# Eight tiles of 25 fetched by one-hot matmuls instead of seven, 17 gathered instead of 18, in the second layer of a graph network kernel

## The chip, the cores and the metric

The kernel runs on one core of a Trainium2 chip. The metric is device time in microseconds. TensorE (PE), VectorE (DVE), ScalarE (ACT), GpSimd (POOL) and SyncE (SP) each run their own instruction list and wait for one another by semaphores. PEld is the weight load in front of a matmul. The matrix engine has two clock levels here, 1.2 and 2.4 GHz; the trace gives the granted clock as a share of the higher one.

## The reference

A graph has 12,500 nodes with 16 features and 400,000 edges, sorted by target `dst`. Two layers each add an edge-dependent message to the nodes. The change lies in the second:

```
h = max(layernorm(x), 0)
ew = (edge_attr_16 @ W_e + b_e).reshape(E, 16, 16)
msg = einsum('ei,eio->eo', h[src], ew)
summed = segment_sum(msg, dst);  cnt = segment_sum(1, dst)
x = x + summed / max(cnt, 1) + bias
```

The kernel must fetch, for each edge, the row `h[src]`, weigh it with the edge's 16 attributes, and sum over the edges that end in the same node.

## The kernel before

The edges are cut into 3125 tiles of 128. Twenty-five tiles make a turn, five turns a block; there are 25 blocks, thus 125 turns. In the program each block but the first and last is one pass of a loop on each engine. In the profiled execution the second layer's turns fill the stretch from about 3350 us to 6211 us.

In a turn the rows `h[src]` of the 25 tiles come in two ways into the buffer `feats`, which exists once:

- **Gathered tiles.** POOL issues one indirect DMA for each tile (L581), which reads 128 rows of 16 numbers from the table `h_rows` in HBM. `GATHERED` lists them in three groups of six. Group k of a turn may be issued once `used` says that the sums of the same tiles of the turn before are done.
- **Fetched tiles.** PE multiplies one-hot matrices with a table of all nodes in on-chip memory (`fetch_rows`, L1652). A tile takes 13 matmuls, one for each block of the table. `FETCHED` lists them in four groups, called F0 to F3 here, of two, two, two and one tiles. They go into two PSUM banks in turn. For this, DVE first makes the one-hots by comparing the ids with `p_hi` (`match_rows`, L1289), in two halves called M0 (four tiles, 13 instructions 512 wide) and M1 (three tiles, 13 instructions 384 wide). After each F, DVE masks and reduces its result (`take_rows`, L1301 and L1306), called T0 to T3 here.

With the rows there, PE computes for each tile one matmul (`sum_tiles`, L1666), in four groups: S0 holds the fetched tiles, S1 to S3 the gathered ones. Its left operand is made by DVE (`make_left`, L1325, called L0 to L3, after the small L1314). ACT copies each turn's sums out of PSUM.

The order on each engine is written by hand in `near_block`. PE in a turn t, where F works for the turn after: F0, S0, S1, F1, S2, F2, F3, S3. In the first turn of a block (turn 0) the products of the block before are projected between F1 and S2 (L1673); in turn 1 they are spread over nodes (L1684) between F2 and F3. DVE in a turn: L0, L1, T0, T1, M0, L2, T2, T3, M1, L3, with the low id bits (`find_lo`, L1333 to L1337) between L1 and T0 in turn 4.

The waits that matter are these. F2 needs T0, F3 needs T1, and F0 of the turn that comes needs T2, since the bank must be empty. F0 also needs M0, and F2 needs M1. S0 needs T3 and L0. S1 to S3 need their gathers landed. T0 to T3 each need their F. L0 to L3 each need their S of the turn before. M0 needs F1, and M1 needs F3, since the one-hots exist once.

A second, general path (`far_tile`) computes both layers for graphs whose sources reach too far; a flag read at run time chooses it. The trace holds no instruction of it.

Of the kernel before, what the change touches and what calls it, by code (L numbers as in the profile page):

```python
# [7 lines left out]
P = 128  # L8
N_NODES, N_EDGES, F = 12500, 400000, 16
LO = P // F  # L10
# [14 lines left out]
WIN = 640  # L25
# [3 lines left out]
CHUNKS = -(-N_NODES // CHUNK)  # L29
GB = 4  # L30
COLS = GT * P
GATHERED = [range(0, 6), range(6, 12), range(12, 18)]
FETCHED = [range(18, 20), range(20, 22), range(22, 24), range(24, 25)]
FROM = FETCHED[0][0]
FT = TURN - FROM
TAKEN = [(FROM, TURN)] + [(r[0], r[-1] + 1) for r in GATHERED]
# [18 lines left out]
BT = 5  # L55
# [58 lines left out]
def build(nc, x_in, src_in, dst_in, ea16_in, ea2_in, w0_in, we_in, be_in, bias_in, out):  # L114
    fp32, fp16, i32 = mybir.dt.float32, mybir.dt.float16, mybir.dt.int32
# [5 lines left out]
    with ctx:  # L121
        def sb(name, shape, dt):
            return ctx.enter_context(nc.sbuf_tensor(name, shape, dt))
# [53 lines left out]
        g = sb("g", [P, TURN * ZC], fp32)  # L177
        g_flat = g[:, :]
        g16 = g_flat.bitcast(fp16)
        late = sb("late", [P, 8064], fp32)  # L180
        space = sb("space", [P, SPAN], fp32)

        h_tab = (w_bd[:, :, :].bitcast(fp16).rearrange("p l r -> p (l r)")[:, 0:PARTS * BLOCKS * P]
                 .rearrange("p (c l q f) -> p c l q f", c=BLOCKS, l=LO, q=PARTS))
        acc_sb = sq[:, :, :].rearrange("p b c -> p (b c)")
        tile_base2 = acc_sb[0:1, 0:BTILES * 2].bitcast(i32).rearrange("p (t a) -> p t a", a=2)
        oh_chunk = acc_sb[:, 0:2 * CHUNK].rearrange("p (a c) -> p a c", a=2)
        def place(flat, at, n, dt):
            end = at[0] + (n + 1) // 2 if dt == fp16 else at[0] + n
# [4 lines left out]
        at = [0]  # L194
# [4 lines left out]
        at = [0]  # L199
# [9 lines left out]
        at = [0]  # L209
# [20 lines left out]
        src_hi16 = place(late, at, P, fp16)  # L230
        at = [0]
        ohT = place(g_flat, at, BLOCKS * FT * P, fp16).rearrange("p (c e) -> p c e", c=BLOCKS)
        oh_node = place(g_flat, at, WIN + LO, fp32)
        at = [0]
        left = place(late, at, TURN * ND, fp32).rearrange("p (t n d) -> p t n d", n=NEAR, d=D1)
        s_kept_of = place(late, at, BTILES * D1, fp32).rearrange("p (t f) -> p t f", f=D1)
# [571 lines left out]
        def _(dve):  # L808
# [611 lines left out]
            with dve.Else():  # L1420
                count[0] = shared
                far_layer()
                between_layers()
                with dve.Fori(0, NBLOCKS) as b:
                    for t in range(BT):
                        dve.wait_ge(rows_here, b * (16 * BT) + (16 * t + 16))
                        for k in range(4):
                            dve.wait_ge(attrs_here[k], b * (16 * BT) + (16 * t + 16))
                        dve.sem_inc(left_made, 4)
                        dve.sem_inc(matched, 2)  # L1430
                        with dve.Fori(0, TURN) as j:
                            far_tile(b * BTILES + (j + t * TURN), 1)
                dve.wait_ge(f_added, 2 * TILES * CHUNKS + FREE)
                dve.sem_inc(acc_copied, 1)
                finish_nodes(BLOCKS)
# [321 lines left out]
```

## Time and profile before

| what | value |
|---|---|
| median of 3 runs | 6251.99 us (6249.98 to 6252.18) |
| the profiled execution, its time | 6254.28 us |
| its span, first to last instruction | 6252.6 us |
| PE busy | 5258.8 us, 84% |
| DVE busy | 5154.6 us, 82% |
| POOL busy | 3341.7 us, 53% |
| ACT busy | 2098.5 us, 34% |
| mean granted clock of TensorE | 0.890 |

Busy shares are averages over two layers with different work. The layer that the change touches lies in the second part of the span; what an engine's share means there has to be read from rows of that stretch. A gather's 0.94 us on POOL is the time of issuing it, and its landing comes later. "issue" as a releaser means that the profile shows nothing that the engine waited for.

### The profile page before, as it was taken

The page shows a single profiled execution, that of the slowest core. Times are in us where ns is not written, and L with a number is a line of the kernel's source. Part 1 is how long each engine was busy: PE and PEld are TensorE (multiplying, and loading weights), DVE is VectorE, ACT ScalarE, POOL GpSimd, SP SyncE. Part 2 cuts the span into 40 slices and gives each one's busy share as a digit, 9 for nine tenths or more (in the row PEclk, how much of TensorE's full clock was granted, in tenths as well). Part 3 has the DMA queues.
Part 4 walks back from the last instruction along what each step waited for, and adds up shares of the span by engine and source line. Part 5 has one row for each costly group of instructions (what it writes and reads, how often), then busy time and mean ns, then how long its engine had stood idle before and what let it go on. Part 6 is the DMA issues. An engine that isn't in the chain of part 4 may idle for free.

```text
span 6252.6 us, 172677 instructions
## 1 busy us (share of the span) xinstructions
PE 5258.8 (84%) x48276; PEld 4169.5 (67%) x48276; DVE 5154.6 (82%) x14310; ACT 2098.5 (34%) x3908; POOL 3341.7 (53%) x4417
## 2 busy tenths in 40 slices
PE   4687888788878887888787899898998998999997
PEld 3465666566656665666565777777777777777776
DVE  6798999899989998999997777777777777777775
ACT  4566666666666666666651000000000000000000
POOL 1333333333333333333323777777777777777775
PEclk8798999999989998999998888898898888988987
DMA  3322222222222222222211222212122222122221
GB/s 110 53 45 49 47 47 45 49 47 46 46 49 46 46 46 48 46 46 46 47 29 23 27 27 27 27 25 29 25 27 28 27 27 27 25 29 25 27 28 20
DMA packets 880499, 239.74 MB, mean 38 GB/s; under 512 B 769371, under 2 KB 856034, under 8 KB 879362
## 3 DMA queue, kind: packets, MB, share of 16 engines
q0 software_dynamic: 142800, 131.36, 12.9%
q1 hardware_dynamic: 736562, 94.65, 9.7%
q8 instruction: 538, 8.81, 0.6%
q14 instruction: 599, 4.91, 0.3%
HBM read 208.64 MB, written 16.95 MB: 36 GB/s over the span
## 4 chain that ended last, share of the span: by engine, by line
PE 42%; DVE 26%; issue 16%; POOL 7%; ACT 4%; DVEq 2%; SPq 1%; DMA 1%; ACTq 0%; POOLq 0%
PE acc L1652 15%; PE acc L1534 10%; DVE space L1048 8%; POOL late L581 7%; PE acc L1666 6%; DVE space L1040 4%; PE ps_o L1673 3%; PE ps_s L1684 3%; DVE space L1020 3%; DVE g L1289 2%; PE ps_s L1491 2%; DVE g L1026 1%; ACT g L655 1%; DVE late L1066 1%; PE ps_s L1520 1%
## 5 line engine op out<-in xcount | busy, mean ns | idle before, releaser
L581 POOL DMA_INDIRECT late<-h_rows,ids x2250 | 2150.7, 956 | 830.1 <-issue 655.7
L1534 PE MATMUL acc<-space 125*128 125x391 f16 (+46 forms) x15350 | 2066.9, 280 | 251.6 <-DVE space L1048 247.2
L1652 PE MATMUL acc<-w_bd,g 128*128 128x256 f16 x11375 | 1594.3, 308 | 187.1 <-DVE late L1306 80.3
L1534 PEld LDWEIGHTS acc<-space 125*128 125x128 f16 x15350 | 1229.5, 99 | 697.7 <-DVE space L1048 324.1
L566 POOL DMA_DIRECT2D late<-p_rows x1250 | 735.6, 588 | 1684.4 <-issue 1322.1
L1652 PEld LDWEIGHTS acc<-w_bd,g 128*128 128x128 f16 x11375 | 1249.0, 112 | 469.5 <-issue 129.6
L675 ACT CAST space<-ps_s 128x512 f16<-128x512 f32 x1875 | 954.6, 515 | 963.4 <-PE ps_s L1491 882.9
L1048 DVE TENSOR_SCALAR space<-iota_hi,late 125x772 f16<-125x772 f16 (+59 forms) x3200 | 992.5, 381 | 8.5 <-PE acc L1534 7.3
L1491 PE MATMUL ps_s<-g,space 128*128 128x128 f16 x6250 | 703.0, 231 | 242.6 <-DVE g L1026 161.2
L1289 DVE TENSOR_SCALAR g<-late,p_hi 128x384 f16<-128x384 f16 (+1 forms) x3250 | 899.5, 351 | 0.0
L1666 PE MATMUL acc<-late 128*119 128x17 f32 x6250 | 724.2, 259 | 116.9 <-DMA late<-h_rows,ids 113.8
L1666 PEld LDWEIGHTS acc<-late 128*119 128x119 f32 x6250 | 722.9, 193 | 137.8 <-issue 73.6
L745 ACT COPY late<-acc 119x425 f32<-119x425 f32 x125 | 64.2, 513 | 2204.1 <-PE acc L1666 2185.1
L1325 DVE TENSOR_TENSOR late<-ps_t,late 128x833 f32<-128x833 f32 x500 | 457.2, 925 | 298.2 <-PE acc L1666 292.5
L1040 DVE TENSOR_TENSOR space<-space,g 125x768 f16<-125x768 f16 (+1 forms) x1150 | 550.2, 520 | 158.5 <-ACT g L685 142.1
L1020 DVE TENSOR_TENSOR space<-g,late 128x640 f16<-128x640 f16 x1250 | 554.5, 485 | 87.5 <-issue 85.0
L1301 DVE SCALAR_TENSOR_TENSOR late<-acc,late 128x512 f32<-128x512 f32 x500 | 310.1, 620 | 339.3 <-PE acc L1652 333.3
L1491 PEld LDWEIGHTS ps_s<-g,space 128*128 128x128 f16 x6250 | 390.1, 100 | 263.3 <-issue 164.9
L559 POOL DMA_DIRECT2D space<-order_rows x625 | 431.6, 691 | 192.9 <-issue 118.4
L655 ACT COPY g<-late 128x640 f16<-128x640 f16 x627 | 455.7, 727 | 163.0 <-DVE space L1020 157.3
L1306 DVE TENSOR_REDUCE late<-late 128x32 f32<-128x512 f32 x500 | 451.8, 904 | 17.1
L665 ACT COPY space<-late 125x768 f16<-125x768 f16 (+1 forms) x575 | 450.9, 785 | 41.5 <-DVE space L1040 41.5
(153 smaller groups left out, 3611.6 us busy)
## 6 DMA issues: line engine op xcount, KB each, us to landing
space<-order_rows POOLq DMA_DIRECT2D x625, 160.0 KB, 3.4
late<-h_rows,ids POOLq DMA_INDIRECT x2250
late<-p_rows SPq DMA_DIRECT2D x1875, 8.0 KB, 1.9
late<-src_rows SPq DMA_DIRECT2D x125, 224.0 KB
late<-p_rows POOLq DMA_DIRECT2D x1250, 8.0 KB, 2.1
late<-in_edge_attr SPq DMA_DIRECT2D x375, 48.0 KB
p_rows<-g SPq DMA_DIRECT2D x26, 512.0 KB, 2.6
late<-in_edge_attr SPq DMA_DIRECT2D x125, 56.0 KB
```

The costliest lines, as they stand in the source:

```text
L566: nc.gpsimd.dma_start(p_near[:, s * GT + j, :], p_rows[ds(node, LO), :].rearrange("n (k c) -> (n k) c", c=PARTS * F)).then_inc(h_here[s], 16)
L581: nc.gpsimd.indirect_dma_start(out=feats[:, j, 0:F], out_offset=None, in_=h_rows, in_offset=bass.IndirectOffsetOnAxis(ap=ids[:, t, j:j + 1 ...
L655: nc.scalar.copy(wide8[:, THIRD[s], :, :].rearrange("p t (n k) -> p (t n) k", k=K), oh8[:, THIRD[t], s * GT:(s + 1) * GT, :].rearrange("p ...
L675: nc.scalar.copy(turned[:, x, 0:cols], ps_s[:, bank, 0:cols]).then_inc(ring_free, 1)
L1020: last = nc.vector.tensor_tensor(tnk[:, s, q, :, :].rearrange("p t (n k) -> p t n k", k=K), wide8[:, THIRD[s], :, :].rearrange("p t (n k) ...
L1040: last = nc.vector.tensor_tensor(lhs[tiles, ring, q, 0:size, :].rearrange("p t (l f) -> p t l f", f=F), wide_lo[tiles, ring, 0:size, :].re ...
L1048: nc.vector.tensor_scalar(oh_hi[tiles, r % OH_RING, 0:end - least], iota_hi[tiles, least:end], ends_of[tiles, 0, 0, r:r + 1], None, ALU.is ...
L1289: last = nc.vector.tensor_scalar(ohT[:, c, low * P:high * P], rows[:, low * P:high * P], p_hi[:, c:c + 1], None, ALU.is_equal)
L1491: last = nc.tensor.matmul(ps_s[:, bank, at:at + P], tnk[:, s, q, j, :], perm[:, s, j, :], start=True, stop=True)
L1534: last = nc.tensor.matmul(acc[:, bank, at:at + n], lhs[0:BTILES, g % KRING, q, r - KSTART[g], :], oh_hi[0:BTILES, r % OH_RING, off:off + n ...
L1652: last = nc.tensor.matmul(ps_f[m % 2][:, j * PARTS * P:(j + 1) * PARTS * P], ohT[:, c, at:at + P], h_tab[:, c, :, :, :].rearrange("p l q f ...
L1666: last = nc.tensor.matmul(s_acc[:, j, :], left[:, j, :, :].rearrange("p n d -> p (n d)"), feats[:, j, :], start=True, stop=True)
```

## The change

Tile 17 of each turn moves from the gathered to the fetched ones. `GATHERED` becomes groups of 6, 6 and 5, and `FETCHED` four groups of two. F3 now has two tiles and thus 26 matmuls, M1 compares four tiles, T3 masks and reduces two, S0 sums eight tiles and S3 five, and L0 and L3 make the left operands for eight and five. The id buffer, the row buffer and the masks grow with `FT` = 8, and so does the one-hot buffer, so that `oh_node` moves from the start of `g` to `acc_sb`, another on-chip buffer. In the general path the count of `left_made` is handed out in two parts, the last one after its load is there.

```
-GATHERED = [range(0, 6), range(6, 12), range(12, 18)]
-FETCHED = [range(18, 20), range(20, 22), range(22, 24), range(24, 25)]
+GATHERED = [range(0, 6), range(6, 12), range(12, 17)]
+FETCHED = [range(17, 19), range(19, 21), range(21, 23), range(23, 25)]
 FROM = FETCHED[0][0]
 FT = TURN - FROM
...
-        late = sb("late", [P, 8064], fp32)
+        late = sb("late", [P, 8192], fp32)
...
+        oh_node = acc_sb[:, 0:WIN + LO]
...
-        oh_node = place(g_flat, at, WIN + LO, fp32)
...
-                        for k in range(4):
+                        for k in range(3):
                             dve.wait_ge(attrs_here[k], b * (16 * BT) + (16 * t + 16))
-                        dve.sem_inc(left_made, 4)
+                        dve.sem_inc(left_made, 3)
                         dve.sem_inc(matched, 2)
+                        dve.wait_ge(attrs_here[3], b * (16 * BT) + (16 * t + 16))
+                        dve.sem_inc(left_made, 1)
```

On POOL, in each turn, the third group of gathers (L581, into `feats`, a part of `late`) now has one fewer:

```order
 L581 DMA late<-h_rows,ids 128x16 x6
 L578 REGISTER_ALU
-L581 DMA late<-h_rows,ids 128x16 x6
+L581 DMA late<-h_rows,ids 128x16 x5
 L576 REGISTER_ALU
 L578 REGISTER_ALU
```

The first two groups are as they were. On PE, a turn inside the loop, before, from S1 over F1, S2, F2 and F3 to S3 (`acc` holds the sums and the fetched rows, `w_bd` the node table, `g` the one-hots):

```order
L1666 MATMUL acc<-late 119x17 x6
L1652 MATMUL acc<-w_bd,g 128x256 x26
L1659 REGISTER_ALU
L1666 MATMUL acc<-late 119x17 x6
L1647 REGISTER_ALU
L1652 MATMUL acc<-w_bd,g 128x256 x26
L1648 REGISTER_ALU
L1652 MATMUL acc<-w_bd,g 128x256 x13
L1666 MATMUL acc<-late 119x17 x6
```

and the same place now, where the lines stand two lower in the file:

```order
L1668 MATMUL acc<-late 119x17 x6
L1654 MATMUL acc<-w_bd,g 128x256 x26
L1661 REGISTER_ALU
L1668 MATMUL acc<-late 119x17 x6
L1649 REGISTER_ALU
L1654 MATMUL acc<-w_bd,g 128x256 x26
L1650 REGISTER_ALU
L1654 MATMUL acc<-w_bd,g 128x256 x26
L1666 REGISTER_ALU
L1668 MATMUL acc<-late 119x17 x5
```

Only F3 has grown, from 13 to 26 matmuls, and S3 has lost one. On DVE, the same turn from M0 over L2, T2, T3 and M1 to L3, before:

```order
L1289 TENSOR_SCALAR g<-late,p_hi 128x512 x13
L1325 TENSOR_TENSOR late<-ps_t,late 128x714
L1301 SCALAR_TENSOR_TENSOR late<-acc,late 128x512
L1306 TENSOR_REDUCE late<-late 128x2x16
L1300 REGISTER_ALU
L1301 SCALAR_TENSOR_TENSOR late<-acc,late 128x256
L1306 TENSOR_REDUCE late<-late 128x16
L1289 TENSOR_SCALAR g<-late,p_hi 128x384 x13
L1325 TENSOR_TENSOR late<-ps_t,late 128x714
```

and now:

```order
L1289 TENSOR_SCALAR g<-late,p_hi 128x512 x13
L1325 TENSOR_TENSOR late<-ps_t,late 128x714
L1301 SCALAR_TENSOR_TENSOR late<-acc,late 128x512
L1306 TENSOR_REDUCE late<-late 128x2x16
L1300 REGISTER_ALU
L1301 SCALAR_TENSOR_TENSOR late<-acc,late 128x512
L1306 TENSOR_REDUCE late<-late 128x2x16
L1289 TENSOR_SCALAR g<-late,p_hi 128x512 x13
L1325 TENSOR_TENSOR late<-ps_t,late 128x595
```

The order is the same; T3's two instructions and M1's thirteen are wider, and L3 is narrower.

## Rows read from the trace of the kernel before

**Rows 1.** Groups by line, POOL, 4000 to 6000 us: count, busy, mean, idle before.

```profile
L581 POOL DMA_INDIRECT late<-h_rows,ids x1582 | 1512.1, 956 | 488.4 <-issue 460.9 <-PE acc L1666 27.5
```

**Rows 2.** Waits of PE, 4000 to 6000 us: total, times, longest.

```profile
PE acc L1666 <- DMA late<-h_rows,ids: 65.6, 44, 3.3
```

**Rows 3.** Timeline of PE, turn 3 of a block: start, length, what, count, idle before.

```profile
4803.43 4.68 PE L1652 MATMUL acc<-w_bd,g 128*128 128x256 f16 x26 [1.60 <-DVE late L1306]
4807.94 2.79 PE L1666 MATMUL acc<-late 128*119 128x17 f32 x26
4810.57 4.67 PE L1652 MATMUL acc<-w_bd,g 128*128 128x256 f16 x26
4815.08 1.32 PE L1666 MATMUL acc<-late 128*119 128x17 f32 x12
4816.25 4.42 PE L1652 MATMUL acc<-w_bd,g 128*128 128x256 f16 x39
4820.50 1.33 PE L1666 MATMUL acc<-late 128*119 128x17 f32 x12
...
4823.63 4.68 PE L1652 MATMUL acc<-w_bd,g 128*128 128x256 f16 x26 [1.80 <-DVE late L1306]
```

**Rows 4.** Timeline of DVE, the same turn.

```profile
4803.40 0.42 DVE L1301 SCALAR_TENSOR_TENSOR late<-acc,late 128x256 f32<-128x256 f32 x1
4803.86 0.58 DVE L1306 TENSOR_REDUCE late<-late 128x16 f32<-128x256 f32 x1
4804.36 3.06 DVE L1289 TENSOR_SCALAR g<-late,p_hi 128x384 f16<-128x384 f16 x13
...
4809.61 2.05 DVE L1325 TENSOR_TENSOR late<-ps_t,late 128x833 f32<-128x833 f32 x2 [0.89 <-PE acc L1666]
...
4815.36 0.69 DVE L1301 SCALAR_TENSOR_TENSOR late<-acc,late 128x512 f32<-128x512 f32 x1 [2.06 <-PE acc L1652]
...
4817.02 4.10 DVE L1289 TENSOR_SCALAR g<-late,p_hi 128x512 f16<-128x512 f16 x13
...
4822.57 1.01 DVE L1306 TENSOR_REDUCE late<-late 128x32 f32<-128x512 f32 x1
```

**Rows 5.** Timeline of PE, marks of two blocks.

```profile
4842.22 1.40 PE L1666 MATMUL acc<-late 128*119 128x17 f32 x12 [1.35 <-DVE late L1325]
4846.10 1.67 PE L1652 MATMUL acc<-w_bd,g 128*128 128x256 f16 x7 [2.48 <-issue]
...
4859.70 7.53 PE L1673 MATMUL ps_o<-wb,late 119*125 119x119 f32 x34
...
5087.83 7.52 PE L1673 MATMUL ps_o<-wb,late 119*125 119x119 f32 x34
...
5115.87 7.72 PE L1684 MATMUL ps_s<-g,late 125*17 125x320 f32 x28
5123.52 1.59 PE L1652 MATMUL acc<-w_bd,g 128*128 128x256 f16 x13
...
5144.75 4.68 PE L1652 MATMUL acc<-w_bd,g 128*128 128x256 f16 x26 [1.90 <-DVE late L1306]
```

**Rows 6.** Timeline of PE, the two ends of the layer.

```profile
3377.17 4.76 PE L1652 MATMUL acc<-w_bd,g 128*128 128x256 f16 x26 [5.37 <-DVE g L1289]
...
3493.69 6.66 PE L1673 MATMUL ps_o<-wb,late 119*125 119x119 f32 x30
...
6111.77 3.40 PE L1673 MATMUL ps_o<-wb,late 119*125 119x119 f32 x15
...
6208.34 2.55 PE L1666 MATMUL acc<-late 128*119 128x17 f32 x12 [4.98 <-DMA late<-h_rows,ids]
```

**Rows 7.** PE busy and granted clock of one stretch: stretch, length, busy, clock, DMA, GB/s.

```profile
4823.60:4828.10 4.50, 4.47 (x26) 0.62 0.14 12
```

**Rows 8.** Timeline of PE, a fetch behind a short pause.

```profile
3582.93 1.39 PE L1666 MATMUL acc<-late 128*119 128x17 f32 x12 [0.43 <-DMA late<-h_rows,ids]
3584.18 4.42 PE L1652 MATMUL acc<-w_bd,g 128*128 128x256 f16 x39
```

## Prediction

> **What bounds the kernel now.** The page's shares (PE 84%, DVE 82%, POOL 53%) mix two layers, so I first read the groups of the second layer alone. POOL issues 1582 gathers in 2000 us; their 1512.1 us and the 488.4 us in front of them make 2000.5 us, so POOL has no free time at all [rows 1]. One gather costs 1.2645 us. Eighteen make a turn of 22.76 us, ninety a block of 113.8 us. The blocks confirm it: from the first projection to the last, 23 blocks on, pass 6111.77 - 3493.69 = 2618.1 us, 113.83 us each [rows 6]. POOL sets the pace.
>
> The waits of PE show how far the others are behind. PE waited 65.6 us in this stretch for gathers to land [rows 2], 3.7 us a block. So the chain of PE and DVE is only a few microseconds shorter than POOL's, and what matters is what this chain takes by itself once it has more to do. I put it together from turns without such a wait, in the timeline.
>
> *Turn 3*, F0 to F0, took 20.20 us [rows 3]: F0 4.51, S0 and S1 2.63, F1 4.51, S2 1.17, F2 and F3 4.25, S3 and a pause 3.13. The pause of 1.80 us ends with T2 on DVE. DVE in turn paused 0.89 us for S0 and 2.06 us for F1 [rows 4]. So the loop is F0, S0, S1, F1 on PE, then T1, M0, L2, T2 on DVE (8.2 us from 4815.36 to 4823.58), then F0 again.
>
> *The block*, again from starts and without waits for gathers [rows 5]: projection to spreading 28.04 us; spreading to the end of F3 9.07 (7.65 plus 13 matmuls of 0.109); from there to turn 3's F0 19.81; turn 3 20.20; turn 4 22.47 less the wait of 1.35 in front of S3, which I put down to gathers, so 21.12; F0 to projection 13.60. The sum is 111.8 us, against POOL's 113.8.
>
> **The change part by part.**
>
> *One gather fewer.* POOL's turn falls by 1.2645 to 21.50 us, its block to 107.5 us [rows 1]. If POOL went on setting the pace, 125 turns would give 158 us. It may run ahead only by a fraction of a turn, since group k waits for the sums of its tiles. With the turns laid out below it falls behind by at most some 5 us in turns 2 to 4 and catches up in turns 0 and 1. A group of six takes 7.6 us to issue and has a turn of 19 us or more from its old sums to its new ones, so even if the landing takes some 3 us (an estimate) 8 us are free. I therefore expect next to no wait for gathers.
>
> *Thirteen matmuls more in F3.* 39 matmuls take 4.25 us at the full clock [rows 3], so 0.109 us each and 1.42 us a turn. In turns 0, 1 and 4 nothing hides them: PE itself is the late one there (projection, spreading, and the 2.48 us plus the broken F0 at the loop's return). In turns 2 and 3 they lie in the pause of 1.8 to 1.9 us in front of F0. S0 gets one tile (0.20 us) and S3 loses it.
>
> *DVE.* T3 goes from 0.42 + 0.58 to 0.69 + 1.01 us, so +0.7; M1 from 3.06 towards M0's 4.10, so +1.0 [rows 4]; L0 grows and L3 shrinks by 119 columns each, no change. Together +1.7 us a turn, all before T0. In turn 3, T0 used to be ready 12.0 - 0.89 - 2.06 = 9.05 us after T2; now 10.75 us. With F1's end at 11.6 (F0 4.5, sums 2.6, F1 4.5) this stayed under cover before. It no longer does if F0 is quick.
>
> *The clock of F0.* This is the unknown price. 26 matmuls take 2.83 us at the full clock and took 4.5 us here, with a granted clock of 0.62 over them, thus part at 1.2 and part at 2.4 GHz [rows 7]. Ahead lay S3 and a pause, 3.1 us without a fetch. With F3 longer, the pause shrinks to about 1 us, and S3 and pause to 2.0 us. Behind S2 with a pause of 0.43 us, 1.8 us together, F2 and F3 ran at 4.42 us, the full clock [rows 8]. So the bounds of F0 are 2.83 and 4.5 us; 2.0 lies nearer 1.8 than 3.1, and I take 2.83.
>
> *The new block.* Turn 3: DVE is bound, 10.75 + 8.2 = 19.0 us; PE needs 2.83 + 2.83 + 4.51 + 1.17 + 5.67 + 0.98 = 18.0 and pauses 1.0, as assumed. Turn 2, from F3's end: 19.8 as before, the pause taking the addition. Turn 4: 21.12 + 1.42 - 1.67 (F0's clock) + 0.4 (F2 waits for T0, later by the low id bits) = 21.3. Projection to spreading: 29.46. Spreading to F3's end: 10.49. F0 to projection: 13.60 + 0.20 = 13.8. The sum is 113.8 us. What POOL gives up, the chain of PE and DVE takes: it now has POOL's old length.
>
> *The ends.* In the first layer-2 turns DVE makes wider one-hots (M1 +1.0) and a wider T3 (+0.7) before PE starts: +1.6 us. Block 0 has neither projection nor spreading and was POOL's, 116.5 us from 3377.17 to the projection [rows 6]; now 4 x 19.0 + 21.3 + 13.8 = 111.1, so -5.4. The last block's final turn has no fetch and waits for gathers alone, 4.98 us before S3 [rows 6]; POOL arrives there earlier and with a shorter group. Its bounds are 1.3 (one gather) and 13 us (the waits gone); I take 8.
>
> *Other edits.* The longer `late`, the moved `oh_node` and the larger loads of ids (a turn ahead of use) cost nothing: the loads have a whole turn, and if they came late, M0 would wait. The wait in the general path isn't executed here.
>
> *Sum*, against the profiled execution's 6254.3 us: 1.6 - 5.4 - 8 + 23 x 0 = -11.8. I add 0.2 us a block, 5 us, since DVE without pauses passes each of its own delays on. That gives 6247.5 for a profiled execution, which stands 2.3 us above the median: **6245 us**, a change of -0.1%. A measurement of this kernel can tell about 0.2%, 12.5 us, from no change.
>
> **The rivals.**
>
> *F0 stays slow.* Were the clock still low in F0 of turns 3 and 4, turn 3 would be 4.5 + 2.83 + 4.51 + 0.28 + 8.2 = 20.3 us (+1.3) and turn 4 22.4 (+1.1). With 24 such blocks +58 us: 6303, **slower**. It decides at the stretch without a fetch ahead of F0: the rows show it full behind 1.8 us and low behind 3.1 us, and mine is 2.0 us. For it speaks that F1 behind S0 and S1, 2.63 us without a pause, ran at 4.51 us too [rows 3], and these sums become longer; against it, rows 8.
>
> *The clock comes up.* PE gets 13 dense matmuls a turn more and fewer idle gaps. F1 costs 1.67 us above its full-clock price each time. If it ran full in turns 0, 1 and at the block's start, the chain would lose up to 3 x 1.67 = 5 us a block (in turns 2 to 4 DVE hides it): 6245 - 24 x 5 = 6125, **faster**; half of it gives 6185. Against it: what lies in front of F1 is the same sums, one tile longer. The Trainium skill, "TensorE: Matmul & The Clock Gate", section "What's actually happening", says that the default state is throttled and activity releases the throttle; by that rule the denser turns would make this rival the likely one. The trace leaves it open: the low stretch comes back in each turn beside a PE that is busy before and behind it [rows 3].
>
> *POOL stays the bound.* All 158 us, 6094 us. It needs a chain of PE and DVE under 107.5 us a block, which even before the additions was 111.8. Only with most fetches at the full clock.
>
> *The chain gets further delays,* with the forecast's clock: DVE has no pause left in turns 2 and 3, and each late F comes back in the turn behind. One microsecond a block gives 6269.
>
> **How the numbers follow.** The forecast, 6245 give or take 15: 0.42, of it 0.14 faster, 0.25 same, 0.03 slower. F0 slow, 6303: 0.18, all slower. Clock up in part or whole, 6125 to 6225: 0.22, of it 0.18 faster, 0.04 same. POOL the bound: 0.02, faster. Further delays, 6255 to 6290: 0.16, of it 0.07 same, 0.09 slower. Together faster 0.34, same 0.36, slower 0.30. The range of 8 in 10 reaches from 6180, which leaves the stronger half of the clock's gain out, to 6305, which takes in the slow F0. The forecast's own range is 6230 to 6260.
>
> **What would show it.** In the profile after: POOL's gathers with idle time of several microseconds in front of the groups, ended by PE's sums, and PE's wait for gathers near zero; the distance between projections near 113.8 us; turn 3 near 19.0 us with F0 at 3.0 us and a pause near 1 us ended by L1308; F3's 13 added matmuls at 1.42 us in turns 0 and 1. A block of 116 us with F0 at 4.7 us would be the first rival, one of 110 us with F1 at 3.0 us the second. The forecast would be wrong if PE still waited for gathers, or if the first layer's time moved.

## The result: 6154.6 us, 1.5% faster, and the profile after

The changed kernel takes 6154.6 us (median of 4, 6150.93 to 6165.35) beside 6250.98 us of the kernel before (6246.57 to 6252.18). The ratio is 0.9848, 95% interval 0.9836 to 0.9861. The forecast was 6245 us, its range 6180 to 6305: the kernel is faster where no change was forecast, and lies below the range. The profiled execution took 6157.95 us with a span of 6156.3, 96.3 us less than before.

The page and two views of the stretch from 4000 to 6000 us in the kernel after: the groups of POOL (count, busy, mean, idle before), and the waits of PE (total, times, longest).

```profile
PE 5259.2 (85%) x49901; PEld 4231.4 (69%) x49901; DVE 5345.0 (87%) x14310; ACT 2099.3 (34%) x3908; POOL 3191.7 (52%) x4292
...
L581 POOL DMA_INDIRECT late<-h_rows,ids x1548 | 1465.9, 947 | 536.0 <-issue 437.3 <-PE acc L1668 98.7
...
PE acc L1654 <- DVE late L1306: 111.9, 102, 2.3
PE acc L1654 <- issue: 10.9, 5, 2.4
```

POOL now waits for PE's sums: 98.7 us, where it was 27.5 [rows 1]. PE's 65.6 us of waiting for gathers [rows 2] are gone, the list has no such line. What is left is the wait for DVE's takes. DVE is 190 us busier, 5345.0 against 5154.6, and PE is exactly as busy as before (5259.2 against 5258.8), although it does 125 x 13 = 1625 matmuls more. That last line deserves attention: 1625 matmuls at the full clock are 177 us, and somewhere PE got them back.

The timeline of PE after (start, length, what, count, idle before): the two projections that stand 23 blocks apart; turn 3 of one block; the return to turn 0; and the marks of turns 0 and 1 of the block ahead.

```profile
3489.74 7.53 PE L1675 MATMUL ps_o<-wb,late 119*125 119x119 f32 x34
...
5475.18 7.52 PE L1675 MATMUL ps_o<-wb,late 119*125 119x119 f32 x34
...
5496.03 3.00 PE L1654 MATMUL acc<-w_bd,g 128*128 128x256 f16 x26
...
5500.99 3.00 PE L1654 MATMUL acc<-w_bd,g 128*128 128x256 f16 x26 [0.80 <-DVE late L1306]
5503.92 7.72 PE L1686 MATMUL ps_s<-sq,late 125*17 125x320 f32 x28
...
5514.42 1.12 PE L1668 MATMUL acc<-late 128*119 128x17 f32 x10
...
5534.13 3.01 PE L1654 MATMUL acc<-w_bd,g 128*128 128x256 f16 x26 [1.27 <-DVE late L1306]
5536.98 3.04 PE L1668 MATMUL acc<-late 128*119 128x17 f32 x28
5539.86 4.61 PE L1654 MATMUL acc<-w_bd,g 128*128 128x256 f16 x26
5544.31 1.33 PE L1668 MATMUL acc<-late 128*119 128x17 f32 x12
5545.48 5.84 PE L1654 MATMUL acc<-w_bd,g 128*128 128x256 f16 x52
...
5552.86 3.01 PE L1654 MATMUL acc<-w_bd,g 128*128 128x256 f16 x26 [0.59 <-DVE late L1306]
...
5573.63 4.68 PE L1654 MATMUL acc<-w_bd,g 128*128 128x256 f16 x26 [2.27 <-DVE late L1306]
...
6021.98 7.54 PE L1675 MATMUL ps_o<-wb,late 119*125 119x119 f32 x34
...
6106.56 2.56 PE L1668 MATMUL acc<-late 128*119 128x17 f32 x12 [2.35 <-DMA late<-h_rows,ids]
6112.76 2.15 PE L1668 MATMUL acc<-late 128*119 128x17 f32 x10 [3.65 <-DMA late<-h_rows,ids]
```

From 3489.74 to 6021.98 lie 23 blocks: 110.10 us each, against 113.83 before [rows 6]. The 96.3 us split into 4.0 ahead of the first projection, 23 x 3.73 = 85.8 in the blocks, and 6.5 behind (134.3 us from the last of these projections to the end, 140.8 before). So the blocks are what has to be explained. Two things in these rows differ from before. F0 at 5573.63, behind the return of PE's loop, is whole. Before, it broke after 7 matmuls at each of the 22 returns [rows 5], lay idle 1.0 to 2.2 us (1.3 on average) and went on. And F1 at 5496.03 takes 3.00 us.

For the second, I went through every block with all its groups on record (20 after, 23 before) and counted those in which a group of 26 matmuls took over 0.8 us more than its 3.0:

| group | before | after |
|---|---|---|
| F1 of turn 1 | 20 of 23 | 4 of 20 |
| F1 of turn 2 | 13 | 7 |
| F0 of turn 3 | 14 | 0 |
| F1 of turn 3 | 14 | 10 |
| F0 of turn 4 | 12 | 3 |
| F1 of turn 4 | 19 | 7 |
| F0 of turn 0 | 22 | 17 |
| F1 of turn 0 | 22 | 12 |

### The profile page after: what moved, and what is told of

It reads as the page before. It is cut to its first block, busy times and chain, and to the rows that moved or that the text cites. A ratio compares the mean times of both kernels' runs of the same rounds, so it can differ in the third digit from the quotient of the medians.

```text
span 6156.3 us, 175802 instructions
## 1 busy us (share of the span) xinstructions
PE 5259.2 (85%) x49901; PEld 4231.4 (69%) x49901; DVE 5345.0 (87%) x14310; ACT 2099.3 (34%) x3908; POOL 3191.7 (52%) x4292
## 4 chain that ended last, share of the span: by engine, by line
DVE 43%; PE 33%; issue 15%; ACT 4%; DVEq 2%; SPq 1%; POOL 1%; DMA 0%; ACTq 0%; POOLq 0%
PE acc L1536 10%; PE acc L1654 10%; DVE g L1289 9%; DVE space L1048 8%; DVE late L1306 4%; DVE space L1040 4%; DVE late L1301 3%; DVE late L1325 3%; PE ps_s L1686 3%; PE ps_o L1675 3%; DVE space L1020 3%; PE acc L1668 2%; PE ps_s L1493 2%; ACT g L655 1%; DVE g L1026 1%
## 5 line engine op out<-in xcount | busy, mean ns | idle before, releaser
L581 POOL DMA_INDIRECT late<-h_rows,ids x2125 | 2012.7, 947 | 870.9 <-issue 602.9
L1654 PE MATMUL acc<-w_bd,g 128*128 128x256 f16 x13000 | 1624.8, 288 | 197.1 <-DVE late L1306 150.0
L1654 PEld LDWEIGHTS acc<-w_bd,g 128*128 128x128 f16 x13000 | 1331.1, 105 | 431.2 <-DVE late L1306 112.4
L1289 DVE TENSOR_SCALAR g<-late,p_hi 128x512 f16<-128x512 f16 x3250 | 1005.5, 383 | 0.0
L1668 PEld LDWEIGHTS acc<-late 128*119 128x119 f32 x6250 | 691.1, 186 | 15.3 <-issue 9.8
L1668 PE MATMUL acc<-late 128*119 128x17 f32 x6250 | 688.8, 253 | 10.3 <-DMA late<-h_rows,ids 9.4
L1301 DVE SCALAR_TENSOR_TENSOR late<-acc,late 128x512 f32<-128x512 f32 x500 | 343.3, 687 | 264.5 <-PE acc L1654 256.8
L1325 DVE TENSOR_TENSOR late<-ps_t,late 128x952 f32<-128x952 f32 x500 | 452.7, 924 | 92.2 <-PE acc L1668 84.2
L1306 DVE TENSOR_REDUCE late<-late 128x32 f32<-128x512 f32 x500 | 506.3, 1013 | 17.1
```

What stands on the lines that cost most here:

```text
L581: nc.gpsimd.indirect_dma_start(out=feats[:, j, 0:F], out_offset=None, in_=h_rows, in_offset=bass.IndirectOffsetOnAxis(ap=ids[:, t, j:j + 1 ...
L1289: last = nc.vector.tensor_scalar(ohT[:, c, low * P:high * P], rows[:, low * P:high * P], p_hi[:, c:c + 1], None, ALU.is_equal)
L1306: nc.vector.tensor_reduce(feats[:, group[0]:group[0] + n, 0:F], part.rearrange("p (t x f) -> p t f x", t=n, f=F), AX.X, ALU.add).then_inc( ...
L1654: last = nc.tensor.matmul(ps_f[m % 2][:, j * PARTS * P:(j + 1) * PARTS * P], ohT[:, c, at:at + P], h_tab[:, c, :, :, :].rearrange("p l q f ...
L1668: last = nc.tensor.matmul(s_acc[:, j, :], left[:, j, :, :].rearrange("p n d -> p (n d)"), feats[:, j, :], start=True, stop=True)
```

## The experiments

Later runs are compared by their ratio to the kernel before on the same chip, and by the length of a block in their trace (first to twenty-fourth projection, divided by 23). These counts are taken from the program, as the profile numbers no instructions; the runs below bear them out. In before the second layer's loop begins at 138, in after at 38, because 13 more matmuls in each turn of the part ahead of the loop move it.

A block read from one trace is known to about 1 us: three executions of the kernel after gave 110.10, 109.24 and 109.95 us. Where it matters, the medians or ratios of the times are given beside it.

### Which part of the change gives the time

**A shift on PE alone.** Met waits move PE's second loop back to 138 in the kernel after, and the loop of the kernel before to 38.

```
             with pe.If(is_far == 0):
+                for _ in range(200):        # before, to 38: 312
+                    pe.wait_ge(far_ready, 1)
                 turn_sums_of_nodes()
```

> The changed kernel with 100 more wait instructions on PE ahead of the second layer (each passes at once), which brings the start of PE's loop to the same place in the instruction stream, modulo 256 instructions, as in the kernel before; the loop itself is untouched. Theory A, placement: in the kernel before, F0 at each return of the loop was broken into 7 and 19 matmuls with about 1.3 us of unexplained idle time between, and ran slow; in the changed kernel it is whole. If that is a matter of where the loop lies, F0 is broken again here and each of the 23 passes is 2 to 3 us longer: 6205 to 6225 us. Theory B, the denser work of PE alone brought the gain and the break vanished for another reason: 6150 to 6165 us, F0 whole.

> The kernel before with 156 more such instructions on PE ahead of the second layer, which puts its loop where the changed kernel has it. Theory A: the break in F0 at the loop's return goes and the chain of PE and DVE is 2 to 3 us a block shorter, but POOL with 18 gathers a turn sets the pace, so the time stays within 0.2% of 6251 us and PE's waits for gathers grow by 2 to 3 us a block. Rival: PE's chain sets the time in the kernel before as well: 6180 to 6205 us.

After with the loop at 138: 6225.77 us, at the upper edge of what was expected, ratio 0.9955 (0.9938 to 0.9971). Its timeline of PE, F0 of turn 0:

```profile
5509.54 1.14 PE L1654 MATMUL acc<-w_bd,g 128*128 128x256 f16 x7 [1.81 <-DVE late L1306]
5512.49 4.21 PE L1654 MATMUL acc<-w_bd,g 128*128 128x256 f16 x19 [1.81 <-issue]
...
5524.07 6.23 PE L1675 MATMUL ps_o<-wb,late 119*125 119x119 f32 x28
```

The break after 7 matmuls is back, at the same place as in before, and the block is 112.51 us; from F0 to the projection pass 14.53 us. Before with its loop at 38: 6264.12 us, ratio 1.0012 (1.0003 to 1.0022); no break, block 113.73. Its waits of PE, 4000 to 6000 us:

```profile
PE acc L1666 <- DMA late<-h_rows,ids: 158.6, 98, 3.5
```

There the healed F0 turned into waiting for gathers, 158.6 us instead of 65.6, thus 5.3 us more in each of the 17.6 blocks of the stretch, where 2 to 3 were expected. This shift does more than mend F0, as the section on the broken F0 shows. So the place of the loop is worth most of the gain once POOL no longer sets the pace, and nothing while it does.

**The gather alone, and the fetch alone.** The kernel before with tile 17 neither gathered nor fetched (its rows are left out of the output), and the kernel after with an 18th gather into a spare buffer.

```
-GATHERED = [range(0, 6), range(6, 12), range(12, 18)]
+GATHERED = [range(0, 6), range(6, 12), range(12, 17)]   # before; FETCHED stays
```

```
+                        if k == 2:                      # after
+                            nc.gpsimd.indirect_dma_start(out=spare[:, :], ..., in_=h_rows, ...
```

> The kernel before with 17 gathers a turn and nothing added: tile 17 is neither gathered nor fetched, its rows keep the value 1. So PE and DVE do exactly the work of the kernel before. By the prediction's block of 111.8 us without waits for gathers, the time is 24 x 2.0 + 12 us below, about 6190 us, with the broken F0 still there. If the clock comes up once PE no longer waits for gathers, 3 us a block less, about 6120 us. If POOL stays the bound: 6094 us.

> The changed kernel with an 18th gather a turn, into a buffer that nothing reads. PE and DVE do the work of the changed kernel, POOL that of the kernel before. If the whole gain comes from the gather that POOL was spared, the time is back at 6240 to 6255 us, with PE waiting for gathers some 3 to 4 us a block. If the gain comes from a clock raised by more matmuls or from the place of the loop, it stays below 6200 us.

17 gathers without the added work: 6137.01 us, ratio 0.9802 (0.9786 to 0.9818), block 109.55, F0 of turn 0 still broken (this loop begins at 138). None of the three expected times (6190, 6120, 6094 us) came: the chain of PE and DVE without added work is 109.55 us a block, not the forecast's 111.8. After with 18 gathers: 6239.63 us, ratio 0.997 (0.9959 to 0.9982), block 113.20, and gathers are waited for again. Its waits of PE, 4000 to 6000 us:

```profile
PE acc L1674 <- DMA late<-h_rows,ids: 34.2, 28, 2.7
```

At one place of the loop (138) the blocks thus read 113.83 before, 109.55 with the gather gone, 112.51 with the fetched tile added. The relief of POOL is worth 4.28 us a block, and the added work takes 2.96 of it back, not all of it as forecast. The medians say the same: 118.5 us gained without the added work, 29.8 us with it (7 of the difference are the waits of the shift), thus some 4.9 and 3.4 us a block.

### What brings F1's clock up

The 18th gather did not bring the low clock back (F1 of turn 1 low in 1 of 22), so POOL's relief is not its cause; with 17 gathers and nothing added it was low in 14 of 23. Two runs change the 13 matmuls and leave the work of DVE and POOL as it is. The first also has 260 met waits ahead of PE's loop, which keep its beginning at 38.

```
-                for j, tile in enumerate(FETCHED[m]):
+                for j, tile in enumerate(FETCHED[m][:1 if m == 3 and FEW[0] else 2]):         # after
+                for j, tile in enumerate(list(FETCHED[m]) * (2 if m == 3 else 1)):            # before
```

> The kernel after, but F3 fetches only its first tile (13 matmuls of 26 left out in every turn of the loop; the place of the loop among PE's instructions is kept). The output of those rows is then wrong; DVE and POOL do what they do in after. Taken at the full clock the 13 matmuls are 1.42 us a turn, and turns 0, 1 and 4 are set by PE: 4.3 us a block. Theory D (the denser PE of the change is what brings F1's clock up): F1 of turn 1 is low again in most blocks (over 12 of 22), F0 of turn 3 too, the block loses 4.3 and gets back 3 to 5 us: 109 to 111 us, time 6130 to 6170. Rival E (the clock comes up for another reason, the shorter group of gathers or DVE's turn): F1 of turn 1 stays at the full clock and the block falls to POOL's 107.5 us, time 6090 to 6110.

> The kernel before with the 13 matmuls of F3 issued twice (the second set computes the same rows again), 18 gathers as before; the loop of PE then stands where it stands in after and in the shifted kernel before. To be compared with that one (6264 us, F1 of turn 1 low in 18 of 21 blocks, waits for gathers 8.7 us a block). POOL sets the pace by both theories, so the time is 6255 to 6270 us and the block 113.8. Theory D: F1 of turn 1 runs at the full clock in most blocks, and the waits for gathers take up what the matmuls free or fall by the 1.42 us a turn that they add where PE is late. Rival E: F1 of turn 1 stays low in 15 or more of 22.

With the 13 left out of the kernel after: 6122.31 us, ratio 0.9768 (0.9752 to 0.9784). Its timeline of PE in turn 3, and two of its stretches (stretch, length, busy, granted clock, DMA, GB/s), which are F0 and F1:

```profile
5526.25 4.68 PE L1656 MATMUL acc<-w_bd,g 128*128 128x256 f16 x26 [2.04 <-DVE late L1306]
5530.76 2.99 PE L1670 MATMUL acc<-late 128*119 128x17 f32 x28
5533.60 4.67 PE L1656 MATMUL acc<-w_bd,g 128*128 128x256 f16 x26
5538.10 1.33 PE L1670 MATMUL acc<-late 128*119 128x17 f32 x12
5539.28 4.42 PE L1656 MATMUL acc<-w_bd,g 128*128 128x256 f16 x39
...
5526.25:5530.76 4.51, 4.51 (x26) 0.62 0.13 11
5533.60:5538.10 4.50, 4.50 (x28) 0.62 0.56 87
```

F0 and F1 run at 0.62 of the full clock, thus partly at 1.2 GHz. This holds for F1 of all turns and F0 of turns 3, 4 and 0, in 23 of 23 blocks. The granted clock is 0.890 to 0.903 over the six executions of this kernel, and 0.922 to 0.925 in after. In the other direction, the kernel before with its 13 matmuls issued twice took 6252.54 us, ratio 0.999 (0.998 to 0.9999), as POOL still sets the pace there. It is to be read beside the shifted kernel before, whose loop stands at the same place. First that one, F3 and F0 ahead of F1 in turn 1; then the one with 26 matmuls in F3:

```profile
5564.15 4.42 PE L1652 MATMUL acc<-w_bd,g 128*128 128x256 f16 x39
...
5569.58 3.00 PE L1652 MATMUL acc<-w_bd,g 128*128 128x256 f16 x26
5572.41 2.79 PE L1666 MATMUL acc<-late 128*119 128x17 f32 x26
5575.05 4.66 PE L1652 MATMUL acc<-w_bd,g 128*128 128x256 f16 x26
```

```profile
5539.78 5.84 PE L1653 MATMUL acc<-w_bd,g 128*128 128x256 f16 x52
...
5546.62 3.00 PE L1653 MATMUL acc<-w_bd,g 128*128 128x256 f16 x26
5549.46 2.79 PE L1667 MATMUL acc<-late 128*119 128x17 f32 x26
5552.09 3.00 PE L1653 MATMUL acc<-w_bd,g 128*128 128x256 f16 x26
```

The last line of each is the same F1 behind the same sums: 4.66 us behind a fetch of 39, 3.00 behind one of 52. Over all 23 blocks F1 of turns 1, 2 and 3 was low in 20, 8 and 15 there, and in 3, 0 and 0 here. For these turns the cause is shown in both directions: the added matmuls themselves keep the clock up. It does not hold everywhere. F1 of turn 4 was low in 15 there and in 21 here, and F0 of turn 0 in 5 there and in 22 here; why is open.

The shifted kernel before, and the kernel after with the 13 left out, differ from the others in one more thing: PE fetches no code in their loop (shown below). That is not the cause. The kernel before fetches code in every pass, the shifted one does not, and F1 of turn 1 is low in 20 of 23 blocks in both.

The price of F3's second tile in the chain is therefore smaller than its length, where 1.42 us in each of the turns 0, 1 and 4 makes 4.3 us a block. The profiled block of 109.23 us without it does not say how much smaller, as that execution was the slowest of its six (6149.86 us, the median 6122.31). The medians say it: 6122.31 us without the 13 matmuls, 6149.7 to 6154.6 with them, and the waits in this run delay its first projection by 13.5 us. That makes 41 to 46 us, an estimate of some 2 us a block. The ratios give somewhat more.

### What bounds the kernel after

> The kernel after with DVE's part of the change taken back in the loop: M1 matches three tiles, T3 takes one (the output of the last tile of a turn is then wrong), PE and POOL unchanged. DVE has 1.7 us less a turn. Theory: DVE sets turns 2 and 3, PE the others; turn 3 falls from 18.7 to PE's 17.5 to 18.0 and turn 2 by as much, the block to 107.7 to 108.7 (POOL's is 107.5): time 6095 to 6125. Rival: PE with its clock sets all turns, and the pauses of PE in front of F0 only change place: 6145 to 6160.

```
+                if half == 1 and not (isinstance(b, int) and b == 0 and t < 2):
+                    high = low + 3           # match_rows
+                if m == 3 and not (...):     # the same condition, take_rows
+                    group = group[0:1]
```

6123.9 us, ratio 0.9785 (0.9769 to 0.9801), block 108.05. Its timeline of PE, two F0, and its waits for gathers from 4000 to 6000 us:

```profile
5499.72 3.01 PE L1658 MATMUL acc<-w_bd,g 128*128 128x256 f16 x26 [0.64 <-DVE late L1310]
...
5516.87 3.01 PE L1658 MATMUL acc<-w_bd,g 128*128 128x256 f16 x26 [0.66 <-DVE late L1310]
...
PE acc L1672 <- DMA late<-h_rows,ids: 54.1, 26, 3.7
```

This turn 3 is 17.15 us, where it is 18.73 after, and PE's waits for gathers are back. DVE's 1.7 us a turn cost 1.5 us a block by the ratios, 2 by the traces. A part of this is the clock again: F1 of turns 2, 3 and 4 is low in 0, 0 and 3 of 23 blocks here, in 8, 11 and 8 in after when all its 23 are counted. Behind DVE comes POOL, as these waits for gathers show.

### What decides the broken F0

> The kernel after with 54 more instructions on PE ahead of the second layer: the loop begins at 92 of a block of 256 instructions, where it begins at 38 in after and at 138 in the shift by 100 that gave 0.9955. In before and in that shift (both at 138) F0 of turn 0 broke after 7 matmuls and stopped for 1.8 us. Theory A (the distance from the loop's beginning to the next multiple of 256, 118 instructions there and 164 here): either it is whole as in after, 6150 to 6165 us, or broken at another matmul, 6200 to 6230; a break that moves back by 46 instructions would fall into F0's end or S0. Rival: the added waits themselves cost what the shift by 100 cost, then half of it shows here, 6185 to 6200 us.

> The kernel after with 110 more instructions on PE ahead of the second layer: the loop begins at 148 of a block of 256, 10 instructions further than in before and in the shift by 100, where F0 of turn 0 broke after 7 matmuls. A matmul is two instructions here (weights and product). Theory A (a fixed multiple of 256 in the program is what PE stops at): the break comes 10 instructions, 5 matmuls earlier, after 2 matmuls, and costs as before: 6200 to 6235 us. Rival (any place but a few, or the count of instructions, decides in another way): F0 whole and 6150 to 6160, or the break still after 7.

> The kernel after with 356 more instructions on PE ahead of the second layer, 256 more than in the shift by 100, so that the loop begins at 138 of 256 again. Theory A: the same break after 7 matmuls with the same price, 6215 to 6235 us, ratio near 0.9955. Rival: no period of 256, F0 whole, 6150 to 6165 us.

The edits are the one shown, with 108, 220 and 712 waits. The first ran with the loop at 92: 6150.19 us, ratio 0.984 (0.9827 to 0.9854), F0 whole, block 109.77. The kernel after, run again beside it, had 6149.7 us, 0.9843 (0.9829 to 0.9856):

> The kernel after, unchanged, as the measure for the three that run beside it on the same chip. By the first measurement (ratio 0.985) 6150 to 6165 us; the chips of the later runs gave before 4 to 9 us more than the first.

At 148: 6231.72 us, ratio 0.9972 (0.9962 to 0.9981), block 112.83. At 138 again, 256 instructions further on: 6260.32 us, ratio 1.0014 (1.0004 to 1.0023), block 112.98. PE's timeline, first at 148, then at 138:

```profile
5409.05 0.61 PE L1654 MATMUL acc<-w_bd,g 128*128 128x256 f16 x2 [1.73 <-DVE late L1306]
5412.24 4.52 PE L1654 MATMUL acc<-w_bd,g 128*128 128x256 f16 x24 [2.59 <-issue]
```

```profile
3628.79 1.66 PE L1654 MATMUL acc<-w_bd,g 128*128 128x256 f16 x7 [2.13 <-DVE late L1306]
3631.56 4.21 PE L1654 MATMUL acc<-w_bd,g 128*128 128x256 f16 x19 [1.10 <-issue]
```

With the loop's beginning 10 instructions later, the break comes five matmuls earlier, at 22 of 22 returns; with 256 more, it comes at the same matmul, at 22 of 22. So it is a place in the program with a period of 256 instructions that PE stops at, when it meets it shortly behind a return. The time of the last run holds a second cost, which I had left out of its expectation: the 356 instructions themselves run once, and its first projection comes at 3529.64, 40 us later than in after. The blocks alone show the price of the break: 112.51, 112.83 and 112.98 us with it, 110.10, 109.24, 109.77 and (below) 109.95 without, 3.0 us a block.

**What PE waits for there.** The view of the DMA queues names a queue for instructions. From 4000 to 6000 us, first before, then after (packets, MB, share of the 16 engines):

```profile
q8 instruction: 159, 2.61, 0.5%
q8 instruction: 163, 2.67, 0.6%
```

Each packet has 16384 bytes, thus 64 for each of 256 instructions, and there are 9 in each pass of PE's loop. At each of the 22 returns one of them starts near the end of the turn before, and F0 begins 1.6 to 1.9 us after that packet has ended. The next one starts 0.3 to 1.1 us behind F0's first matmul and has ended by 2.0 us. In the five kernels with a broken F0 (before, its version with 17 gathers, and the shifts to 138, 148 and 138 again), F0 goes on 1.2 to 1.6 us after the end of this second packet, at every return. In the two-block body of the next section, 12 of the 13 F0 of turn 0 that stand inside the body have neither packet beside them. So the break, and what a return adds to the pause ahead of F0, are waits for code, although the profile puts that pause down to DVE in 17 of 23 blocks of after. Where the place lies far enough behind the loop's beginning, PE comes to it later than the code and does not stop.

In two runs queue 8 carries nothing in this stretch: the kernel before shifted to 38, and the kernel after with 13 matmuls left out. Their loops begin at 38 and are shorter by 130 instructions than that of after. In the first of them F0 of turn 0 has no idle time at all ahead of it in 17 of 23 blocks. There the loop's code is not fetched again. The kernel before has the same short loop, begins it at 138 and fetches it in every pass, so the place alone can decide this too; and as that shift edits PE's program only, the queue is PE's. The shift of the kernel before thus took away both waits for code, and it is the shifts of the kernel after that single out the break. By what rule of length and place a loop is fetched again is open.

The Trainium skill, "Runtime: NRT & Kernel Launch", section "Instruction fetch mechanics", says that instructions arrive in blocks of 256 which the sequencer fetches one ahead, and that a taken branch to a block not at hand waits for a fetch. The traces agree with the period, with the moved break, and with a fetch at each return, by the packets of queue 8.

### What the return itself costs, and a faster version

> The kernel after with waits that are already met put ahead of the first layer's loops, which move their beginning among the instructions of PE from 140 to 0 of a block of 256 and of DVE from 170 to 42, and more of them behind, so that the second layer's loops stay where they are. In after the first layer's loop shows at each of its 24 returns a stop of 2.3 us on PE a few matmuls in, and one of 3.4 us on DVE. Theory: the place decides these stops too; at least one of them goes, and where it is on the path the first layer loses 1 to 3.4 us a return: 6070 to 6130 us. Rival: the stops stay or are covered by the other engine: 6150 to 6165.

> The kernel after with the first layer's loops moved on PE and DVE, once more, now beside after on the same chip. The first run gave 6137.5 us, ratio to before 0.9801 against 0.9848 of after on another chip; its trace has the first projection only 4 us earlier. Theory: the move gains 4 to 15 us; rival: nothing, the difference was the chip's.

> The kernel after with two blocks in the body of PE's loop of the second layer, so that PE goes back to the loop's beginning 11 times instead of 23. In after F0 of turn 0, the first group behind the return, has 2.06 us of idle time ahead of it and runs low in 17 of 20 blocks (1.43 us above its price at the full clock); the same group inside a block (F0 of turn 3) has 1.04 us and no low clock. Theory: the return costs the difference, 1.0 + 1.4 = 2.4 us where it falls away, 12 x 2.4 = 29 us: time 6120 to 6130 beside 6154, and every second F0 of turn 0 at 3.0 us. Rival: the idle time is DVE's and only changes its name, F0 of turn 0 stays low for what lies ahead of it: under 6 us.

> The kernel after with both changes that ran some 8 us below it (two blocks in the body of PE's loop; the first layer's loops moved). In the run of two blocks the pause ahead of F0 of turn 0 was 1.37 us without a return and 2.0 to 2.5 us behind one, 0.9 us for 12 of 23 blocks, 11 us. If both gains are real and lie in different layers they add: ratio 0.980 to 0.981, 6125 to 6135 us. Rival: one of them is chance, 0.982 or more.

The edit of the third, in PE's loop only (the first two use waits as above, 232 on PE and 256 on DVE ahead of the first layer's loop, 280 and 256 behind):

```
-                with pe.Fori(0, LAST - 1) as k:
-                    near_block(k + 1)
+                with pe.Fori(0, (LAST - 2) // 2) as k:
+                    near_block(k * 2 + 1)
+                    near_block(k * 2 + 2)
+                near_block(LAST - 1)
```

The first layer's loops moved: 6137.55 us, 0.9801 (0.9785 to 0.9817), which neither theory had, and again 6140.85, 0.9822 (0.9809 to 0.9836) beside after's 0.9843; by these intervals alone the gain is not shown. DVE's stops at its own return, which this shift was to move too, stayed: from 700 to 3200 us they take 72.7 us in after and 78.3 us here. Two blocks in a pass: 6141.42 us, 0.9821 (0.9808 to 0.9835), so 8 us where the theory said 29, and the interval still touches after's. Its F0 of turn 0, first inside the body, then behind the return:

```profile
3808.82 4.68 PE L1654 MATMUL acc<-w_bd,g 128*128 128x256 f16 x26 [1.37 <-DVE late L1306]
...
3919.04 4.68 PE L1654 MATMUL acc<-w_bd,g 128*128 128x256 f16 x26 [2.26 <-DVE late L1306]
```

Most of the pause is DVE's T2 and stays; the return adds 0.9 us here and 1.1 us on average. And the clock is low in both (11 of 13 inside, 9 of 10 behind a return), so it does not come from the return. Here the rival was nearer. Both together: 6132.09 us, 0.9805 (0.9788 to 0.9821).

The last runs use the rule. In the first layer PE's loop begins at 140 and stops too. Twenty-two instructions ahead of it bring the two loops to 162 and 60.

```
             turn_attributes(0, 0, 0)
+            for _ in range(44):
+                pe.wait_ge(ident_made, 1)
             edge_block(0)
```

> The kernel after with 22 instructions on PE (met waits) ahead of both layers' loops and nothing else: the first layer's loop begins at 162 instead of 140, the second's at 60 instead of 38. In the runs with the first layer's loops moved, the pass of its loop fell from 124.96 to 123.64 us, 1.3 us in each of some 20 passes, but the padding of 256 instructions on PE and on DVE ahead of the second layer gave most of it back (256 instructions of PE delayed the first projection by 33 us in the shift by 356). Theory A: both loops whole, 1.3 x 20 = 26 us less than after: 6120 to 6130 us. Rival: the first layer's gain came from DVE's shift (to 42), which is not made here: 6148 to 6160.

> The same with two blocks in the body of PE's second loop. It gave 8 us by itself, 11 by its pauses. If the gains add: 33 us less than after, 6112 to 6122 us. Rival: turn 0 is bound by DVE once PE is early: as the run with the shift by 22 alone.

> The kernel after, unchanged, as the measure beside the two: 6145 to 6160 us, ratio 0.984.

The three ran at 6126.57, 6102.3 and 6150.75 us; ratios 0.9807 (0.9794 to 0.982), 0.9767 (0.9754 to 0.9781) and 0.9838 (0.9825 to 0.9852). Waits of PE and of DVE between 700 and 3200 us, in the kernel after and in the one with the 22:

```profile
PE ps_s L1493 <- issue: 42.1, 20, 2.7
...
DVE space L1040 <- ACT g L685: 117.2, 20, 6.4
```

```profile
PE ps_t L1511 <- ACT space L675: 41.5, 40, 1.9
...
DVE space L1040 <- ACT g L685: 87.7, 20, 4.4
```

PE's 20 stops of 2.1 us are gone. They had the same sign as the others: each ended 1.2 to 1.5 us after the end of a packet of queue 8. Part of their time went into a longer wait of PE for ACT, and DVE waits 29.5 us less for ACT. The first projection comes at 3463.32, 21.9 us earlier than in the run of after beside it (3485.23). With two blocks in a pass too, the time falls by another 24.3 us and the block from 109.88 to 108.94 us. Expected were 6112 to 6122 us, and 8 us was all that the same edit gave above: here its gain is clear of the intervals, but its size is open. This last version, which leaves nothing out, is 0.8% faster than the kernel after (6102.3 to 6150.75 us), its interval clear of after's.

## Why the prediction was wrong, and where it was right

**The step that failed: "F0 to projection 13.60 + 0.20 = 13.8".** It took the broken F0 from the rows of before [rows 5] as the price of the loop's return. It was the price of the loop's place, and the change itself moves that place from 138 to 38. Measured: 10.9 us on average over the blocks of after (11.84 in the one shown), and 14.0 where a shift puts the loop back (14.53 in the one shown). By the blocks of all runs the break is worth 3.0 us each, 23 x 3.0 = 69 us of the 96. None of the rivals had it. The runs show that the broken F0 is a wait for code. The row names no releaser ("issue"), which was the hint that its cause was not known and that its price needed two bounds.

**The second step that failed: the clock of F1.** The forecast kept F1 low everywhere and gave the rival *the clock comes up* 0.22. That rival was right in its mechanism for F1 of turns 1 to 3, and partly in size: in turn 1 F1 is low in 4 blocks of 20, not in 20 of 23. Projection to spreading was to be 29.46 us and is 28.74 in the block shown (29.05 on average), although F2 now waits 0.80 us there for T0. With the loop at 138, so without the first error, the block is 112.5 to 113.0 us against the forecast's 113.8, which is 18 to 30 us over 23 blocks. The argument against the rival, that the same sums lie ahead of F1, looked only one step back; the two runs with 13 matmuls less and more show that F3 ahead of them counts. The rule of the Trainium skill that the prediction cited, that activity releases the throttle, had pointed this way.

**The third: "The sum is 111.8 us".** This chain of the kernel before, without waits for gathers, is 109.55 us in the run with 17 gathers and nothing added. The sum used one turn 3 of 20.20 us [rows 3], in which F0 and F1 were both low; in that run turn 3 took 18.89 us on average. Against this, the added work was priced at 2.0 us a block and took 2.96 at the same place of the loop. The two errors partly cancel, so it is in part luck that 113.8 us comes so near to the 112.5 to 113.0 us at 138.

**Right.** No wait for gathers between 4000 and 6000 us. POOL runs ahead with 98.7 us of waits for PE's sums. F3's addition: spreading to the end of F3 took 10.50 us, forecast 10.49. From there to turn 3's F0 19.71, forecast 19.8. F0 of turn 3 at the full clock behind a pause near 1 us in 20 blocks of 20, and the turn 18.73 us, forecast 19.0. Turn 4 20.77, forecast 21.3. The first layer did not move.

**The ends.** Forecast 1.6 - 5.4 - 8 = -11.8 us, measured -4.0 - 6.5 = -10.5. The last block's waits for gathers fell as read: 3.65 us ahead of S3 instead of 4.98 [rows 6]. The 5 us added for further delays did not show.

**The relation of the two bounds.** "What POOL gives up, the chain of PE and DVE takes" holds nearly, at a loop's place of 138: 6225.77 us, -0.45%. By the medians above the chain took back some 82 us of 118.5, and not all. POOL's own pace is a little quicker than the 1.2645 us a gather that the forecast took, which held the 27.5 us of waiting for PE [rows 1]: without such waits it is 1.247 us before and 1.229 after, 104.5 us for a block of 85. The rest of the gain, some 70 us, is an effect of placement that the forecast had not priced.

## What to carry to other kernels

An idle row with "issue" a few instructions behind a loop's return is a cost of its own. See in the view of the DMA queues whether instruction packets run inside the loop. If they do, count where the loop begins in the period of 256 instructions before you add or remove instructions ahead of it, and test the place with a few met waits, since the same stop can be bought off (here 22 instructions gave 24 us). A loop that is not fetched again has neither this stop nor the pause at the return. When a matmul engine alternates between its two clock levels, price added dense matmuls from both sides: in these runs they cost some 2 us a block, by estimate, where their length was 4.3. And a gain in a stage that is not the bound, as the healed loop in the kernel before, shows as a longer wait elsewhere.

## What the chip showed that was not expected

- A stop of 1.0 to 2.8 us on PE at a fixed place of the program with a period of 256 instructions, where it lies some 10 to 20 instructions behind a loop's beginning (138, 148). With the beginning at 92, 60 or 38, thus 60 instructions or more ahead of that place, there is none. The return without it costs about 1 us.
- Both are waits for code: at the break PE goes on 1.2 to 1.6 us after the end of a packet of 16384 bytes on the instruction queue. The loop is fetched with 9 such packets in every pass, and in two kernels whose loop is 130 instructions shorter and begins at 38, with none.
- Met waits on PE are not free: 356 more instructions delayed the first projection by 40 us, 100 by 7 us, and 54 by nothing, as PE waits there for DVE's one-hots anyway.
- F1, the same 26 matmuls, takes 3.00 or 4.66 us by whether F2 and F3 ahead of it had 52 or 39 matmuls; this was seen in turns 1 to 3, and in turn 4 it was not so. F0 of turn 0 stayed low in most blocks in every kernel but the shifted one of before, and why is open: neither the return, nor the break, nor the fetching of code decides it (with 13 matmuls left out nothing is fetched, and it is low in 23 of 23).
